# New orders of the work within one step for TensorE, VectorE and ScalarE

## The edit

The calls in the three `step` functions come in a new order; no call is added, left out or moved to another engine. The condition `if ahead:` goes, since `ahead` is set in each call of `step`, and so do calls of `between` with arguments that nothing answers to. On VectorE the order changes over the whole step. On ScalarE and TensorE the first calls, up to the first scores, stay as they were. The diff has VectorE's part in full, of ScalarE's the part around the two exponentials, and of TensorE's the part from the second scores to the first value block.

```diff
--- before.py
+++ after.py
@@ -968,85 +968,70 @@
 
                 rope_cos(p4, 4)
                 rope_sin(p4, 4)
+                rope_add(p4, 4)
+                soft_mask(p4, 0)
+                pieces(4)
+                rope_high(p4, 4)
+                soft_max(p4, 0)
+                rope_split(p4, 4)
+                if out4:
+                    add_out(out4, 0)
+                soft_shift(p4, 0)
+                if out4:
+                    add_out(out4, 1)
+                soft_mask(p4, 1)
+                rescale(ahead, 2, 2)
+                soft_max(p4, 1)
+                soft_norm(p4, 0)
                 between("rope", 4)
-                soft_mask(p4, 0)
-                rope_add(p4, 4)
-                soft_max(p4, 0)
-                rope_high(p4, 4)
-                soft_shift(p4, 0)
-                rope_split(p4, 4)
-                pieces(4)
-                if out4:
-                    add_out(out4, 0)
-                    between("out", 0)
-                soft_norm(p4, 0)
-                soft_mask(p4, 1)
-                if ahead:
-                    rescale(ahead, 2, 2)
-                soft_max(p4, 1)
-                if out4:
-                    add_out(out4, 1)
+                soft_shift(p4, 1)
+                rope_cos(ahead, 0)
+                rope_sin(ahead, 0)
+                if out4:
+                    add_out(out4, 2)
+                pt_copy(p4, 0)
+                rescale(ahead, 3, 0)
+                pieces(0)
+                if out4:
                     between("out", 1)
-                soft_shift(p4, 1)
-                if ahead:
-                    rope_cos(ahead, 0)
-                if ahead:
-                    rope_sin(ahead, 0)
-                    between("rope", 0)
-                if out4:
-                    add_out(out4, 2)
-                    between("out", 2)
+                rope_add(ahead, 0)
                 soft_norm(p4, 1)
-                pt_copy(p4, 0)
-                if ahead:
-                    rescale(ahead, 3, 0)
-                    rope_add(ahead, 0)
-                    rope_cos(ahead, 1)
                 if out4:
                     add_out(out4, 3)
-                    between("out", 3)
-                if ahead:
-                    rope_high(ahead, 0)
-                pieces(0)
-                if ahead:
-                    rope_sin(ahead, 1)
-                    between("rope", 1)
-                if ahead:
-                    rope_split(ahead, 0)
-                    rope_add(ahead, 1)
-                    rope_cos(ahead, 2)
-                    rope_high(ahead, 1)
+                pieces(1)
+                rope_cos(ahead, 1)
+                rope_sin(ahead, 1)
+                rope_add(ahead, 1)
+                if out4:
+                    add_out(out4, 4)
+                rope_high(ahead, 0)
+                between("rope", 1)
+                if out4:
+                    between("out", 4)
                 pt_copy(p4, 1)
-                if out4:
-                    add_out(out4, 4)
-                    between("out", 4)
+                rope_high(ahead, 1)
+                rope_split(ahead, 0)
+                rope_split(ahead, 1)
+                pieces(2)
+                if out4:
...
+                if out4:
+                    rescale_out(out4, 1, 2)
+                rescale(ahead, 2, 1)
+                rescale(ahead, 0, 4)
+                rescale(ahead, 1, 1)
                 exps(p4, 0)
-                if ahead:
-                    rescale(ahead, 2, 1)
-                    rescale(ahead, 0, 4)
-                    rescale(ahead, 1, 1)
-                if out4:
-                    rescale_out(out4, 1, 2)
-                if ahead:
-                    rescale(ahead, 0, 5)
                 if out4:
                     rescale_out(out4, 2, 0)
-                if ahead:
-                    rescale(ahead, 1, 2)
-                    rescale(ahead, 0, 6)
+                rescale(ahead, 0, 5)
+                rescale(ahead, 1, 2)
                 if out4:
                     rescale_out(out4, 2, 1)
-                if ahead:
-                    rescale(ahead, 1, 3)
+                rescale(ahead, 0, 6)
+                rescale(ahead, 1, 3)
+                if out4:
+                    rescale_out(out4, 2, 2)
+                rescale(ahead, 2, 3)
+                rescale(ahead, 1, 4)
                 if out4:
                     rescale_out(out4, 3, 0)
-                    rescale_out(out4, 2, 2)
-                if ahead:
-                    rescale(ahead, 1, 4)
+                rescale(ahead, 2, 4)
                 exps(p4, 1)
-                more()
-                if ahead:
-                    rescale(ahead, 1, 5)
-                    rescale(ahead, 2, 3)
                 if out4:
                     rescale_out(out4, 3, 1)
-                if ahead:
-                    rescale(ahead, 1, 6)
-                    rescale(ahead, 2, 4)
+                rescale(ahead, 1, 5)
                 if out4:
                     rescale_out(out4, 4, 0)
                     rescale_out(out4, 3, 2)
-                if ahead:
-                    rescale(ahead, 3, 1)
-                    rescale(ahead, 2, 5)
-                if ahead:
-                    rescale(ahead, 3, 2)
+                rescale(ahead, 3, 1)
+                rescale(ahead, 1, 6)
                 if out4:
                     rescale_out(out4, 4, 1)
-                if ahead:
-                    rescale(ahead, 2, 6)
-                if out4:
+                rescale(ahead, 2, 5)
+                more()
+                rescale(ahead, 3, 2)
+                if out4:
+                    rescale_out(out4, 4, 2)
                     rescale_out(out4, 5, 0)
-                if ahead:
-                    rescale(ahead, 3, 3)
...
+                quantum(ahead, 1, 1)
+                quantum(ahead, 0, 4)
+                if out4:
+                    out_quantum(out4, 1, 3)
                 scores(p4, 1)
-                if ahead:
-                    quantum(ahead, 2, 2)
-                    quantum(ahead, 0, 5)
                 if out4:
                     out_quantum(out4, 2, 0)
-                if ahead:
-                    quantum(ahead, 1, 2)
-                if out4:
-                    out_quantum(out4, 1, 3)
-                if ahead:
-                    quantum(ahead, 0, 6)
+                quantum(ahead, 2, 2)
+                quantum(ahead, 0, 5)
+                quantum(ahead, 1, 2)
                 if out4:
                     out_quantum(out4, 2, 1)
-                if ahead:
-                    quantum(ahead, 1, 3)
-                if out4:
                     out_quantum(out4, 3, 0)
-                if ahead:
-                    quantum(ahead, 0, 7)
+                quantum(ahead, 0, 6)
+                quantum(ahead, 1, 3)
                 if out4:
                     out_quantum(out4, 2, 2)
-                if ahead:
-                    quantum(ahead, 1, 4)
-                    quantum(ahead, 2, 3)
+                quantum(ahead, 0, 7)
+                quantum(ahead, 2, 3)
+                quantum(ahead, 1, 4)
+                if out4:
+                    out_quantum(out4, 2, 3)
+                transpose_probs(p4, 0)
+                quantum(ahead, 2, 4)
+                quantum(ahead, 1, 5)
                 if out4:
                     out_quantum(out4, 3, 1)
-                    out_quantum(out4, 2, 3)
-                if ahead:
-                    quantum(ahead, 1, 5)
-                transpose_probs(p4, 0)
-                if ahead:
-                    quantum(ahead, 3, 0)
-                    quantum(ahead, 1, 6)
-                    quantum(ahead, 2, 4)
+                quantum(ahead, 3, 0)
+                quantum(ahead, 2, 5)
                 if out4:
                     out_quantum(out4, 4, 0)
                     out_quantum(out4, 3, 2)
-                if ahead:
-                    quantum(ahead, 1, 7)
-                    quantum(ahead, 3, 1)
-                    quantum(ahead, 2, 5)
+                quantum(ahead, 3, 1)
+                quantum(ahead, 1, 6)
                 if out4:
                     out_quantum(out4, 4, 1)
                     out_quantum(out4, 3, 3)
-                if ahead:
-                    quantum(ahead, 3, 2)
                 weigh_values(p4, 0)
-                if ahead:
-                    quantum(ahead, 2, 6)
+                quantum(ahead, 1, 7)
+                if out4:
+                    out_quantum(out4, 4, 2)
+                quantum(ahead, 3, 2)
+                transpose_probs(p4, 1)
                 if out4:
                     out_quantum(out4, 5, 0)
-                if ahead:
-                    quantum(ahead, 3, 3)
-                if out4:
-                    out_quantum(out4, 4, 2)
-                if ahead:
-                    quantum(ahead, 2, 7)
-                if out4:
+                quantum(ahead, 2, 6)
+                quantum(ahead, 3, 3)
```

(203 more changed lines are left out.)

27 lines of the change are left out of this document (5 added, 22 removed).

## The program it belongs to

```python
hidden = einsum('bct,bcd->bdt', x, weights[condition])       # reshaped to tokens x 1024
q = dequant_matmul(hidden, qw_q, scales_q)                   # 32 heads of 128
k = dequant_matmul(hidden, qw_k, scales_k)                   # 8 heads of 128
v = dequant_matmul(hidden, qw_v, scales_v)
# dequant_matmul: x @ ((qw - 8) * scale), one scale per 128 input rows and output column
q, k = rope(q), rope(k)                                      # x * cos + rotate_half(x) * sin
scores = q @ k.T / sqrt(128), causal                         # 4 query heads share a k and v head
ctx = softmax(scores) @ v
x = x + dequant_matmul(ctx, qw_o, scales_o)
x = x + ffn(second_condition(x))                             # not touched by the change
```

## The kernel as it stood

| | before |
| --- | --- |
| time, median of 3 runs | 1817.74 us (1816.66 to 1819.64) |
| the profiled execution, its time | 1817.38 us |
| its span in the profile | 1815.3 us |
| TensorE matmul (PE) busy | 1712.2 us, 94% |
| VectorE (DVE) busy | 1534.9 us, 85% |
| ScalarE (ACT) busy | 1380.7 us, 76% |
| mean granted clock of TensorE | 0.987 |

### Its profile

One profiled execution on the slowest core, in us unless ns is written; L12 is line 12 of the kernel. 1 busy time (PEld: TensorE's weight loads), 2 busy tenths in 40 slices (PEclk: granted clock), 3 DMA queues, 4 the chain that ended last, 5 costly groups with the idle time before them and its releaser, 6 DMA issues. The chain is left out here.

```text
span 1815.3 us, 34787 instructions
## 1 busy us (share of the span) xinstructions
PE 1712.2 (94%) x13270; PEld 927.1 (51%) x13270; DVE 1534.9 (85%) x2590; ACT 1380.7 (76%) x2341; POOL 60.3 (3%) x50
## 2 busy tenths in 40 slices
PE   5789999999999999999999999999999978999989
PEld 4544555555555555555555555555555534555444
DVE  5899999898989898989899898989898888766632
ACT  4658888989888889898888888898888875443410
POOL 0200000000000000000000000000000001111100
PEclk8999999999999999999999999999999999999999
DMA  7430111021103010201021011103013111100001
GB/s 227 138 91 1 48 47 48 1 65 19 48 1 83 1 48 13 71 13 36 24 59 48 1 50 34 48 1 79 5 56 108 48 59 59 70 36 24 36 24 47
DMA packets 118529, 87.02 MB, mean 48 GB/s; under 512 B 11868, under 2 KB 110564, under 8 KB 118372
## 3 DMA queue, kind: packets, MB, share of 16 engines
q1 hardware_dynamic: 117732, 84.73, 15.7%
q10 hardware_dynamic: 640, 0.13, 0.0%
HBM read 76.45 MB, written 8.39 MB: 47 GB/s over the span
## 5 line engine op out<-in xcount | busy, mean ns | idle before, releaser
L1330 ACT ACTIVATE pj<-pj,ratio 128x512 f32<-128x512 f32 x865 | 579.0, 689 | 77.2 <-PE pj L1667 70.8
L1665 PE MATMUL pj<-hid,wts 128*128 128x512 f16 x1024 | 392.8, 384 | 30.0 <-ACT pj L1330 11.0
L1667 PE MATMUL pj<-hid,wts 128*128 128x512 f16 x1024 | 390.7, 382 | 0.0
L1339 ACT ACTIVATE sbk<-sbk,wts 128x512 f32<-128x512 f32 x384 | 263.9, 687 | 27.4 <-PE sbk L1732 22.5
L1339 ACT ACTIVATE sa<-sa,wts 128x512 f32<-128x512 f32 x384 | 263.3, 686 | 8.5 <-PE sa L1732 8.4
L1665 PEld LDWEIGHTS pj<-hid,wts 128*128 128x128 f16 x1024 | 100.0, 98 | 195.4 <-ACT pj L1330 86.1
L1677 PEld LDWEIGHTS tp<-wts,hid 128*128 128x128 f16 x3072 | 181.7, 98 | 31.2 <-DVE wts L569 3.5
L1677 PE MATMUL tp<-wts,hid 128*128 128x128 f16 x3072 | 192.5, 219 | 0.1
L1330 ACT ACTIVATE ex<-ex,ratio 128x512 f32<-128x512 f32 x193 | 130.3, 675 | 12.9 <-PE ex L1667 12.7
L1667 PEld LDWEIGHTS pj<-hid,wts 128*128 128x128 f16 x1024 | 100.8, 98 | 73.9 <-issue 1.4
L739 DVE SCALAR_TENSOR_TENSOR work<-pj,ratio,cos_t 128x512 f32<-128x512 f32 x128 | 95.5, 746 | 32.0 <-PE pj L1667 31.9
(11 more groups left out here) (250 smaller groups left out, 2987.6 us busy)
## 6 DMA issues: line engine op xcount, KB each, us to landing
wts<-qo_d SPq DMA_DIRECT2D x64, 256.0 KB, 3.0
y<-x_d SPq DMA_DIRECT2D x7, 2048.0 KB, 8.3
wts<-qq_d SPq DMA_DIRECT2D x35, 256.0 KB, 3.2
int_even<-qq_d SPq DMA_DIRECT2D x29, 256.0 KB, 3.0
out_d<-y SPq DMA_DIRECT2D x11, 512.0 KB, 2.6
work<-qv_d SPq DMA_DIRECT2D x16, 256.0 KB, 6.9
work<-sv_d SPq DMA_DIRECT2D x16, 256.0 KB, 8.3
hid<-wb_d SPq DMA_DIRECT2D x4, 1024.0 KB, 9.5
```

Source lines behind the costliest of these rows:

```text
L1330: act.activation(unit_bank[u][:, :], unit_bank[u][:, :], ACT.Copy, scale=ratio[:, KT * u + j:KT * u + j + 1]).then_inc(u_scaled[u], 1)
L1339: act.activation(out_bank[t % 2][:, :], out_bank[t % 2][:, :], ACT.Copy, scale=o_ratio[:, REP * t + h:REP * t + h + 1]).then_inc(o_scaled[ ...
L1665: mm(bank[:, :], w_int[:, u, j, :], hid[:, 0, j, CH * c:CH * (c + 1)], start=j == 0, stop=False, skip_group_check=True)
L1667: mm(bank[:, :], w_int[:, u, j, :], hid[:, 1, j, CH * c:CH * (c + 1)], start=False, stop=True, skip_group_check=True).then_inc(u_done[u], 1)
```

## A guess before measuring

TensorE was taken to set the pace in the 31 step executions, busy 237.03 of 240 us mid-run. With no work removed, 0.4 us less waiting a step, 12 us in all, gave 1805 us, range 1788 to 1821 us.

## On the chip

Faster: a run takes 2.3% less time than it did.

The kernel took 1776.32 us (1775.31 to 1778.92), against 1817.89 us before, measured beside it: a ratio of 0.9773 (95% interval 0.976 to 0.9787), 41.6 us less. The two profiled executions have spans of 1774.0 and 1815.3 us.

A forecast was written before the change was run, and what follows sets the result against it.

The forecast's parts named there:

- ceiling: All late starts of the one step read, on TensorE: an order can give back at most about 1.65 us a step, 51 us.
- small late starts: Other TensorE delays in the step read, 0.05 to 0.14 us each, about 0.8 us together; should shrink where ScalarE rescales just in time.
- 0.4 us a step, 12 us: The gain taken over the 31 executions of the step programs: 0.4 us a step, 12 us in all.
- the wait for unit 3's second pair: TensorE waiting for VectorE's rescaling at unit 3, 0.32 us of a step; may go or stay.
- 0.52 us at the head: TensorE waiting for ScalarE's rescaling at the step's head, 0.52 us; expected to stay because both engines keep their old order there.
- The way in which it was to be slower: Second transposition and value product wait for VectorE in weight-converting steps; 0.5 us a step makes 1833 us; slower: chance 0.17.

## Review

### Why the prediction was wrong

The direction was right and the size was not: 1805 us was forecast with a range of 1788 to 1821 us, and 1776.32 us measured. The main cause of the gain is that TensorE, whose work is the same, waits less in 30 of the 31 steps: their time fell from 1331.1 to 1290.2 us, by 40.9 of the 41.3 us by which the profiled executions differ. A late start, below, is how much later TensorE starts a call than where nothing holds it back.

The prediction had added up the waits of one step to a ceiling: an order can give back at most 1.65 us a step, 51 us. The average stayed under it, 1.32 us a step, but the ceiling was too low. The small late starts of that step were taken as about 0.8 us and come to 1.2 us, so that all of them are 2.06 us, and the last of the 31 steps alone gave back 4.5 us.

The step that failed is the term "0.4 us a step, 12 us" for what is gained: 1.32 us a step, 40.9 us, were measured. In the middle of the run 1.2 us a step went: 0.35 at unit 3's second pair, 0.47 from the second scores to the first transposition, and 0.38 from there to the first value product. The term was mis-sized for three reasons.

First, the wait for unit 3's second pair was left open ("may go or stay"). It went, from 0.38 to 0.03 us a step. VectorE had normalized the second pair of heads ahead of rescaling unit 3. With that one call moved behind the rescaling in the kernel before, the time fell by 10 us, to 1806.43 us; moved back in the kernel after, it rose by 60 us, to 1836.75 us. The prediction had set VectorE's coming earlier against the rescaling's having three multiplications instead of five to hide in, and had not decided. The normalization, 1.6 us of VectorE's time, is the larger of the two; two pairs of multiplications take 0.86 us.

Second, the small late starts were expected to shrink, and they did so by more than was taken. They were put down to ScalarE's rescaling, and to VectorE's rescaling of unit 2, which shows no late start in the step that was read. They are two limits side by side: ScalarE's pace, and VectorE's addition of output tile 1, which stood behind a normalization and the row maxima and ended 0.05 us before TensorE took up tile 3. Making ScalarE's exponentials shorter in the kernel before, which leaves out a part of the softmax, gave 1817.7 us against 1817.4, no gain, and left the late starts from the second scores to the first transposition at 0.62 us a step, before 0.61. Moving the addition forward alone brought them to 0.43, but gave 1818.4 us against 1817.4, no gain either: in the fourth step of a group a scaling of weights moved with it, and VectorE waited 1.04 us for its transfer instead of 0.32. Both edits together, with the second normalization moved behind the rescaling of unit 3 as well, brought the late starts of this stretch to 0.13 us a step, the 0.14 of the kernel after, and the time to 1795.8 us. In the kernel after TensorE ends tile 1 ahead of the second scores, VectorE adds it before it normalizes, and ScalarE does the second exponential after the first transposition. That this is how ScalarE's limit is eased without shorter exponentials is read from the trace and not shown: with the two exponentials moved back in the kernel after this stretch had 0.08 us in three steps of four, where TensorE had lost 2 us a step ahead of it.

Third, one step was taken for all. Its 0.52 us at the head were said to stay, as TensorE's and ScalarE's calls there are the same. They stood in one step of four only, and they went. There ScalarE's first rescaling of an output waits for ratios that VectorE works out at the end of the step before; it began 1.96 us into the step before and 1.37 us after. This is ScalarE's wait in the kernel before:

```profile
829.87 0.66 ACT L1339 ACTIVATE sbk<-sbk,wts 128x512 f32<-128x512 f32 x1 [0.67 <-DVE wts L633]
```

But other small late starts came in at the head, and over all steps it has 0.20 us before and 0.22 after, so this miss is no part of the gain. What is part of it are steps that differ from the one read: the first three full steps and the last had late starts of 3.2 to 5.4 us each, where the step that was read had 2.06 us, and these four gave 11 us of the gain.

The way in which it was to be slower, VectorE late at the second transposition and the value product, didn't come: late starts from the first value product to the end of the step are 0.36 us before and 0.37 after. But the thought behind it, that an order can make VectorE late, was no small matter. VectorE's new order with the old orders of the others took 1983.11 us, 167 us more; ScalarE's two exponentials four and two calls earlier in the kernel after took 1856.19 us, 80 us more. The three orders are worth 41.6 us together.

Open is what brings the 0.38 us a step between the first transposition and the first value product, unit 3's second pair left aside; no run isolates it. The traces show two things there. In three steps of four, two later pairs, of units 1 and 2, start 0.05 and 0.15 us late before, behind a rescaling that begins only when the pair just ahead of the transposition has ended; in the order after, more pairs stand between, and both start on time. In the fourth step of a group unit 3's first pair starts 0.48 us late before and 0.08 after. VectorE there scales the next group's value weights: in the old order ahead of the work that frees unit 3's bank, with waits for their transfer of up to 0.66 us, in the new order behind the rescaling of unit 3, where it waits for none. What the fourth step had beyond the others in this stretch fell from 0.73 to 0.09 us, which makes 0.16 of the 0.38 us a step.

### What to carry to other kernels

Where three engines work through fixed orders and each is about 90% busy or more, a late call costs by what waits behind it in the queue. So a change of order is judged by the distance between starts on the engine that sets the end, summed over all kinds of steps and not over one. A small wait may have two causes of nearly the same length: before it is counted as gain, see how long ahead of the next dependent start the other engine's product is ready. A call that waits for a transfer holds back all that stands behind it, so look where it stands when a neighbour is moved. And an order found for one engine holds only with the orders of the others it was found with.

### What the runs showed of the hardware

One multiplication on GpSimd stretched one instruction of VectorE from 0.69 to 4.09 us in the kernel before, in the last of the 31 steps. The timeline of before, VectorE, GpSimd, TensorE:

```profile
1391.79 4.09 DVE L792 TENSOR_TENSOR work<-work,rmax 128x512 f32<-128x512 f32 x1
1395.81 0.68 DVE L788 TENSOR_TENSOR qb<-work,qb 128x512 f16<-128x512 f32 x1
...
1391.54 3.80 POOL L536 TENSOR_TENSOR work<-work,misc 128x2048 f32<-128x2048 f32 x1 [1161.61 <-DMA work<-wse_d]
...
1396.63 0.91 PE L1692 MATMUL tp<-kb,qb 128*128 128x64 f16 x24 [2.76 <-DVE qb L788]
1397.35 0.61 PE L1665 MATMUL ex<-hid,wts 128*128 128x512 f16 x1
1397.75 0.63 PE L1667 MATMUL ex<-hid,wts 128*128 128x512 f16 x1
```

VectorE's subtraction, with both inputs in SBUF, ends 0.54 us after GpSimd's multiplication. In the kernel before with the addition of output tile 1 moved ahead of the row maxima, the multiplication fell on other instructions. VectorE and then GpSimd there:

```profile
1397.20 0.69 DVE L788 TENSOR_TENSOR qb<-work,qb 128x512 f16<-128x512 f32 x1
1398.29 0.75 DVE L812 SCALAR_TENSOR_TENSOR y<-sbk,wts,y 128x512 f32<-128x512 f32 x1 [0.40 <-PE sbk L1732]
1398.96 0.67 DVE L770 TENSOR_REDUCE rsum<-work 128x8 f32<-128x512 f32 x1
1399.67 0.20 DVE L772 RECIPROCAL rinv<-rsum 128x8 f32<-128x8 f32 x1
1399.91 2.00 DVE L774 TENSOR_TENSOR work<-work,rinv 128x512 f32<-128x512 f32 x1
...
1397.24 4.12 POOL L536 TENSOR_TENSOR work<-work,misc 128x2048 f32<-128x2048 f32 x1 [1165.51 <-DMA work<-wse_d]
```

The addition (one input in PSUM), the row sums and the reciprocal take their usual time beside GpSimd; the product of two SBUF inputs takes 2.00 us and ends 0.55 us after GpSimd. The first line, also with two SBUF inputs, began 0.04 us before GpSimd and wasn't held. This fits that it is the two SBUF inputs that matter, though the instructions differ in more than that. The Trainium skill, "SBUF — State Buffer", section "SBUF: two separate sides", says that VectorE with two SBUF inputs and GpSimd share a port pair that whoever starts first holds for its whole instruction; these lines agree.

In the kernel before the stall made the second scores start 2.92 us late, and TensorE stood idle for 2.76 us. The starts after it are 0.40 to 0.43 us apart instead of 0.22. Busy time, granted clock (third number from the right) and DMA of before, around the multiplication and after the idle time:

```profile
1390.00:1396.00 6.00, 3.87 (x18) 1.52 (x16) 6.00 (x6) 3.26 (x7) 3.80 (x1) 1.00 0.78 258
1398.00:1400.00 2.00, 2.00 (x6) 0.71 (x5) 1.99 (x4) 1.49 (x3) 0.00 (x0) 0.50 1.09 347
```

The same view of the kernel after, around the multiplication:

```profile
1350.00:1356.00 6.00, 6.00 (x50) 3.08 (x49) 5.94 (x5) 5.73 (x11) 3.61 (x1) 1.00 0.82 263
```

After the idle time the granted clock is 0.50, 1.2 instead of 2.4 GHz, and four pairs start 0.40 to 0.42 us late each, 1.66 us in all. In the kernel after GpSimd's multiplication is as long (3.61 us) and stretches VectorE's instruction to 3.38 us, but it falls 1.7 us into the step instead of 5.4, TensorE has other work until VectorE is through, and the clock stays at 1.00, here and in the 6 us behind it. The 2.92 and the 1.66 us, both gone after, are the 4.5 us that the last step gave; they hang on where that one multiplication falls.
